# The last pair of a transformer block in two halves: from head sums to stored output one half of the tokens at a time

## The edit

For the last pair alone the chain from the head sums on is issued per half i, with instructions and semaphores of its own (`t_...`). The sums of half 1 go from GpSimd to VectorE, as do the product with the expert weights and the last residual sum. The transposes and products use the banks `ps_m`, `ps_s`, `ps_o` of the attention beside `ps_d`. Half 0 begins in parts 13 to 15 of the last pair's own step. Each half is stored by itself. `whole(p)` is true for all pairs but the last, and stands where `on(p)` stood for the old chain. The half-wise functions that are left out here are the old ones with a slice of one half.

```diff
+        last = pairs - 1
+        def whole(pair):
+            return 0 <= pair < last
+        t_up = (ps_o[0], ps_d[0])
+        t_gate = (ps_o[1], ps_m[0])
...
 # SyncE
+            for i in range(2):
+                sp.wait_ge(t_res_done, i + 1)
+                sp.dma_start(out_pairs[last, :, i, :], x_res[:, last_r, i, :]).then_inc(stored, 16)
...
 # TensorE
+            def tail_project_out(i):
+                pe.wait_ge(t_oT_split, i + 1)
+                for kk in range(CH):
+                    mm = split_mm(ps_m[1][:, wide(i)], (oT_hi[:, kk, half(i)], oT_lo[:, kk, half(i)]),
+                                  w(1536 + kk * DIM, DIM), kk == 0, kk == CH - 1)
+                mm.then_inc(t_attn_done, 1)
...
+            def tail():
+                tail_o_transposed(1)
+                tail_g_transposed(0)
+                down(last - 1, 0)
+                tail_project_out(1)
+                tail_gate_logits(0)
+                tail_experts_up(0, 0)
+                tail_experts_up(0, 1)
+                tail_g_transposed(1)
+                down(last - 1, 1)
+                tail_gate_logits(1)
+                tail_experts_up(1, 0)
+                tail_experts_transposed(0)
+                tail_experts_up(1, 1)
+                tail_down(0)
+                tail_experts_transposed(1)
+                tail_down(1)
...
+                    if t == 13 and p == last:
+                        tail_o_transposed(0)
+                    if t == 15 and p == last:
+                        tail_project_out(0)
+                    if t == 2 and p == pairs:
+                        tail()
...
 # ScalarE
+            def tail():
+                tail_o_copy(1)
+                tail_modulated(0)
+                tail_exp(0)
+                tail_tanh(0)
+                tail_modulated(1)
+                tail_exp(1)
+                tail_tanh(1)
+                tail_s_copy(0)
+                tail_s_copy(1)
...
+                    if t == 13 and p == last:
+                        tail_o_copy(0)
...
 # VectorE (next_of_tail: the next operation waits until this one has ended)
+            def tail_sum():
+                dve.wait_ge(norm_done, 8 * pairs)
+                dve.wait_ge(oT_done, last)
+                o = o_grp
+                next_of_tail(nc.vector.tensor_tensor(o[:, :, 0:2, :], o[:, :, 0:2, :], o[:, :, 2:4, :], ALU.add))
+                next_of_tail(nc.vector.tensor_tensor(o_sum[:, 1, :, :], o[:, :, 0, :], o[:, :, 1, :], ALU.add))
+                nc.vector.tensor_tensor(o_sum[:, 1, :, :], o_sum[:, 1, :, :], o[:, :, 4, :],
+                                        ALU.add).then_inc(osum_done, 1)
...
+            def tail_gated_v(i):
+                dve.wait_ge(t_s1_done, i + 1)
+                dve.wait_ge(t_uv_done, 2 * i + 2)
+                next_of_tail(nc.vector.tensor_tensor(s_act[:, i, :], s_act[:, i, :], t_gate[i][:, :], ALU.mult))
+                nc.vector.tensor_tensor(s_act[:, i, :].rearrange("p (e r) -> p e r", e=NEXP),
+                                        s_act[:, i, :].rearrange("p (e r) -> p e r", e=NEXP),
+                                        view(wexp[:, i, 0:1], [(1, NEXP), (0, RANK)]),
+                                        ALU.mult).then_inc(t_s3_done, 1)
...
+            def tail():
+                tail_o_low(1)
+                tail_g_low(0)
+                tail_attn_out(1)
+                tail_stats(1)
+                tail_top_two(0)
+                tail_norm(1)
+                tail_weights(0)
+                tail_gated_u(0)
+                tail_gated_v(0)
+                tail_g_low(1)
+                experts_out(last - 1, last - 1)
+                tail_top_two(1)
+                tail_gated_u(1)
+                tail_weights(1)
+                tail_s_low(0)
+                tail_gated_v(1)
+                tail_out(0)
+                tail_s_low(1)
+                tail_out(1)
...
+                    if t == 14 and p == last:
+                        tail_o_low(0)
+                    if t == 15 and p == last:
+                        tail_attn_out(0)
+                        tail_stats(0)
+                    if t == 1 and p == pairs:
+                        tail_sum()
+                        tail_norm(0)
+                    if t == 2 and p == pairs:
+                        tail()
...
 # GpSimd
+                    if t == 1 and p == pairs:
+                        for i in range(2):
+                            tail_inv_std(i)
+                    if t == 13 and p == last:
+                        add_bias(last, last_r)
```

More of the change, by code:

```diff
@@ L285, in adaln_block @@
         x1_done = sem("x1_done")
+        t_oT_done = sem("t_oT_done")
+        t_oT_evac = sem("t_oT_evac")
+        t_oT_split = sem("t_oT_split")
+        t_attn_done = sem("t_attn_done")
+        t_attn_evac = sem("t_attn_evac")
+        t_x1_done = sem("t_x1_done")
+        t_var = sem("t_var")
+        t_rs_done = sem("t_rs_done")
+        t_ln2_done = sem("t_ln2_done")
+        t_gT_done = sem("t_gT_done")
+        t_g_full = sem("t_g_full")
+        t_g_evac = sem("t_g_evac")
+        t_g_split = sem("t_g_split")
+        t_lg_done = sem("t_lg_done")
+        t_dlt_done = sem("t_dlt_done")
+        t_ed_done = sem("t_ed_done")
+        t_uv_done = sem("t_uv_done")
+        t_th_done = sem("t_th_done")
+        t_s1_done = sem("t_s1_done")
+        t_s3_done = sem("t_s3_done")
+        t_sT_done = sem("t_sT_done")
+        t_sT_evac = sem("t_sT_evac")
+        t_sT_split = sem("t_sT_split")
+        t_down_done = sem("t_down_done")
+        t_res_done = sem("t_res_done")
+        own_tail = sem("own_tail")
         own_ln1 = sem("own_ln1")
@@ L300, in on, with half, wide @@
             return not isinstance(pair, int) or 0 <= pair < pairs
+        last = pairs - 1
+        last_r = last % 2
+        def whole(pair):
+            return 0 <= pair < last
+        def half(i):
+            return slice(i * P, (i + 1) * P)
+        def wide(i):
+            return slice(i * DIM, (i + 1) * DIM)
+        t_up = (ps_o[0], ps_d[0])
+        t_gate = (ps_o[1], ps_m[0])
         def done(pair):
@@ L440, in step @@
                     maxima(p + 1, (u + 1) % RING, 0)
-                if on(p - 2):
+                if whole(p - 2):
                     wait_apart(sp, res_done, p - 1, settled)
@@ L465, in _ @@
             run_steps(sp, step)
-            sp.wait_ge(stored, 16 * pairs)
+            for i in range(2):
+                sp.wait_ge(t_res_done, i + 1)
+                sp.dma_start(out_pairs[last, :, i, :], x_res[:, last_r, i, :]).then_inc(stored, 16)
+            sp.wait_ge(stored, 16 * (pairs + 1))
             sp.wait_ge(v_out, 16 * pairs)
@@ L530, in down @@
                 if i == 0:
-                    bank_left(p, (oT_split, done(p + 1)))
+                    bank_left(p, (oT_split, min(done(p + 1), last)))
                 for e in range(4):
@@ L714, in own_transposed, with tail_o_transposed @@
                                     own_sb[:, n % 2, :], ident[:, :]).then_inc(own_back, 1)
+            def tail_o_transposed(i):
+                pe.wait_ge(osum_done, 2 * last + i + 1)
+                pe.wait_ge(max_done, 16 * pairs)
+                for k in range(CH):
+                    mm = nc.tensor.transpose(ps_m[0][:, (2 * i + k) * P:(2 * i + k + 1) * P],
+                                             o_sum[:, i, k * HP:(k + 1) * HP, :].rearrange("p h c -> p (h c)"),
+                                             ident[:, :])
+                mm.then_inc(t_oT_done, 1)
@@ new lines, in tail_project_out, with tail_g_transposed @@
+            def tail_project_out(i):
[4 more added lines that the diff above has]
+                mm.then_inc(t_attn_done, 1)
+            def tail_g_transposed(i):
+                pe.wait_ge(t_ln2_done, i + 1)
+                pe.wait_ge(exp_done, 16 * pairs)
+                for k in range(CH):
+                    mm = nc.tensor.transpose(ps_s[0][:, (2 * i + k) * P:(2 * i + k + 1) * P],
+                                             xn2[:, i, k * P:(k + 1) * P], ident[:, :])
+                mm.then_inc(t_gT_done, 1)
@@ new lines, in tail_gate_logits, with tail_experts_up @@
+            def tail_gate_logits(i):
+                pe.wait_ge(t_g_evac, i + 1)
+                for kk in range(CH):
+                    mm = nc.tensor.matmul(ps_s[1][:, i * NEXP:(i + 1) * NEXP], g32[:, kk, half(i)],
+                                          gatew[:, kk, :], start=(kk == 0), stop=(kk == CH - 1))
+                mm.then_inc(t_lg_done, 1)
+            def tail_experts_up(i, n):
+                pe.wait_ge(t_g_split, i + 1)
+                if i == 0:
+                    pe.wait_ge(norm_done, 8 * pairs)
+                elif n == 0:
+                    pe.wait_ge(s2_done, 2 * last)
+                else:
+                    pe.wait_ge(t_oT_split, 2)
+                for kk in range(CH):
```

(187 more changed lines are left out.)

## The computation

```python
# x: 8 sequences of 2048 tokens, 256 channels; 16 heads of 16; segments of 128 tokens
h = layernorm(x) * (1 + ca) + sa
q, k, v = h @ Wq + bq, h @ Wk + bk, h @ Wv + bv
out = attn(q, k, v)                              # within a segment
for n in (s - 2, s - 1, s + 1, s + 2):           # neighbours: every fourth key, weight 1/4
    out += attn(q, k[n][::4], v[n][::4]) / 4
x = x + ga * (out @ Wo + bo)
h = layernorm(x) * (1 + cb) + sb
top2, w = top_k(h @ gate_w, 2), softmax(...)     # 8 experts of rank 64
s = silu(h @ Wu) * (h @ Wv)                      # all experts
x = x + gb * sum_over_top2(w * (s @ Wo_expert))
```

## Baseline

| what | us |
|---|---|
| time, median of 3 (2504.13 to 2510.98) | 2508.51 |
| profiled execution: its own time / its span | 2506.25 / 2504.5 |
| TensorE busy / VectorE busy / ScalarE busy / GpSimd busy | 2439.1 / 2110.0 / 1650.6 / 1224.2 |
| last normalised head sum begins | 2467.99 |
| three sums of the groups on GpSimd, begin of the first, of the last | 2468.56, 2470.71 |
| output projection of the last pair, begin | 2473.56 |
| second norm of the last pair, begin on VectorE | 2480.14 |
| its gate logits, begin | 2483.36 |
| its last product with the gate branch, begin | 2490.48 |
| its down projection, begin; gated result on VectorE | 2495.11; 2499.78 |
| its last residual sum on GpSimd, begin | 2500.54 |

### Profiler output for the unedited kernel

The page is one execution under the profiler, slowest core; times in us unless marked ns, Lnnn a source line. Parts: engine busy times, 40 slices in busy tenths (PEclk is TensorE's granted clock), DMA queues, the critical chain, the costliest instruction groups (busy, mean ns, idle before and its releaser), DMA issues.

```text
span 2504.5 us, 69348 instructions
## 1 busy us (share of the span) xinstructions
PE 2439.1 (97%) x25064; PEld 2177.9 (87%) x25064; DVE 2110.0 (84%) x5471; ACT 1650.6 (66%) x3559; POOL 1224.2 (49%) x1235
## 2 busy tenths in 40 slices
PE   4899999999999999999999999999999999999997
PEld 4788898898898898889889889889889889889886
DVE  5678888888888888888888888888888888888884
ACT  4466666666676676666667666666666666666652
POOL 4345455455455455455455455445445545545432
PEclk8689999999999999999999999999999999999999
DMA  8544654554654654653553564464464464464410
GB/s 157 86 73 79 101 77 82 102 79 79 103 82 78 100 85 78 97 89 77 94 89 79 92 97 72 90 99 73 87 100 76 85 101 77 83 101 77 73 40 24
DMA packets 226866, 213.69 MB, mean 85 GB/s; under 512 B 47184, under 2 KB 217816, under 8 KB 226528
## 3 DMA queue, kind: packets, MB, share of 16 engines
q1 hardware_dynamic: 226528, 209.26, 49.6%
HBM read 80.90 MB, written 22.37 MB: 41 GB/s over the span
## 4 chain that ended last, share of the span: by engine, by line
PE 94%; DVE 2%; DMA 1%; POOL 1%; issue 1%; SPq 1%; ACT 0%; POOLq 0%; DVEq 0%; ACTq 0%
PE ps_o L695 18%; PE ps_d L478 14%; PE ps_d L479 12%; PE ps_d L480 12%; PE ps_o L706 6%; PE ps_s L675 5%; PE ps_m L655 5%; PE ps_s L677 5%; PE ps_m L657 4%; PE ps_d L618 3%; PE ps_d L558 3%; PE ps_o L713 2%; PE ps_o L699 2%; PE ps_d L610 2%; PE ps_d L589 1%; PE ps_d L524 1%
## 5 line engine op out<-in xcount | busy, mean ns | idle before, releaser
L1056 DVE TENSOR_REDUCE mx<-ps_m 128x16 f32<-128x512 f32 x1024 | 698.8, 683 | 51.4 <-PE ps_m L657 46.8
L829 ACT ACTIVATE probs<-ps_s 128x512 f32<-128x512 f32 x1024 | 592.9, 592 | 156.6 <-PE ps_s L677 153.5
L695 PE MATMUL ps_o<-v_blk,probs 128*128 128x68 f32 x4096 | 660.8, 279 | 1.9 <-DVE o_grp L1074 1.1
L695 PEld LDWEIGHTS ps_o<-v_blk,probs 128*128 128x128 f32 x4096 | 555.3, 194 | 2.7 <-issue 1.5
L655 PE MATMUL ps_m<-KS,QS 96*128 96x128 bf16 x2048 | 345.9, 222 | 18.3 <-ACT KD L809 16.7
L675 PE MATMUL ps_s<-QS,KS 106*128 106x128 bf16 x2048 | 349.3, 224 | 2.0 <-DMA QS<-mT 2.0
L1306 POOL TENSOR_TENSOR s_act<-s_act,wexp 128x512 f32<-128x512 f32 x128 | 133.5, 1043 | 443.9 <-DVE wexp L1139 281.7
L657 PE MATMUL ps_m<-KD,QS 96*128 96x128 bf16 x2048 | 341.5, 220 | 0.0
L677 PE MATMUL ps_s<-QS,KD 106*128 106x128 bf16 x2048 | 341.1, 220 | 0.0
L675 PEld LDWEIGHTS ps_s<-QS,KS 106*128 106x128 bf16 x2048 | 190.5, 100 | 94.8 <-issue 81.6
L1074 DVE TENSOR_TENSOR o_grp<-ps_o,rsum 128x320 f32<-128x320 f32 x512 | 251.6, 491 | 17.5
(11 more groups left out here) (139 smaller groups left out, 6537.6 us busy)
## 6 DMA issues: line engine op xcount, KB each, us to landing
KS<-parts SPq DMA_DIRECT2D x384, 128.0 KB, 4.7
QS<-parts SPq DMA_DIRECT2D x384, 128.0 KB, 6.2
gates<-g_scr SPq DMA_DIRECT2D x64, 384.0 KB, 3.7
v_dil<-v_scr SPq DMA_DIRECT2D x256, 68.0 KB
x_in<-in_L_attn_x_dram SPq DMA_DIRECT2D x64, 256.0 KB, 4.2
x_res<-in_L_attn_x_dram SPq DMA_DIRECT2D x64, 256.0 KB, 2.7
out_dram<-x_res SPq DMA_DIRECT2D x64, 256.0 KB, 4.7
QS<-mT SPq DMA_DIRECT2D x256, 20.0 KB
```

What stands on the lines that cost most here:

```text
L695: mm = nc.tensor.matmul(bank[:, at:at + 4 * VW], pr[:, 1, :], v_blk[:, i, k * HP + j, :, :].rearrange("p g w -> p (g w)"), start=True, sto ...
L829: nc.scalar.activation(probs[:, t % PROBS, :, :, :].rearrange("p k n q -> p (k n q)"), ps_s[t % 2][:, :], ACT.Exp).then_inc(exp_done, 1)
L1056: nc.vector.tensor_reduce(mx[:, i, j, :, :].rearrange("p k s -> p (k s)"), ps_m[t % 2][:, :].rearrange("p (s n) -> p s n", n=ND), AX_X, AL ...
```

## On the chip

The kernel needs nearly the same time, 0.49% less.

The changed kernel takes 2492.85 us, median of six runs (2490.11 to 2497.39), against 2504.74 us for six runs of the old one: ratio 0.9951, interval 0.9934 to 0.9968, so 11.9 us or 0.49% less. The profiled execution, one of the six, took 2494.72 us with a span of 2492.6 us.

What follows compares the result with a forecast made beforehand. The prediction took TensorE to bound the steady part, but the drain to be a chain of waits with no engine full. Its terms summed to 29.1 us against 36.0, 6.9 less, giving 2501.6 us, range 2496.5 to 2506.0.

Steps and rivals of the forecast that it cites:

- The start of half 0 in the loop step ahead of the drain: Steps 13 to 15: a half projection on TensorE and about 2 us of VectorE should start half 1's path 1.0 us later.
- The drain after that: From the end of the last normalised head sum to the end, along half 1's path: forecast 28.1 us.
- sums on VectorE: Drain: three sums leave GpSimd, where they take 2.9 us; VectorE should need 1.6 us.
- transposed, split, projected: Drain: transposing, splitting and projecting half 1 behind half of the earlier pair's down projection, 4.0 us.
- residual, statistics, norm: Drain: half 1's residual, statistics, power on GpSimd and norm, with half 0's top two between, 3.4 us.
- low part behind half 0's gates: Drain: half 1's low part, waiting behind half 0's weights and gates on VectorE, 4.2 us.
- weights, other half's low part, two products: Drain: weights, the other half's low part and two products, 3.8 us.
- transposes, copy, low part: Drain, ahead of the down projection: transposes, copy and low part, 2.7 us.
- down projection: Drain: 12 passes between full and half rate, 2.0 us.
- store: End of the drain: the store takes as long as in the old kernel, 2.7 us.
- The step that failed: Claim that only the drain, 36.0 us from the last normalised head sum's end, and the three steps ahead can move.
- The way to the other side: TensorE at half rate over 24 up-projection passes (4.8 us), 3 us more stalls in steps 13 to 15: 2509.4 us.

## Looking back

### Why the drain's sum came out and the time did not

The time fell from 2504.74 to 2492.85 us, by 11.9. In the traces 7.2 of this are the change's, and 4.7 stand in the first 190 us, where no changed instruction has run.

The main cause of the change's part is that the last pair's chain runs in two halves, so that one half's TensorE work and waits lie under the other's VectorE work. From the begin of the last normalised head sum to the end (the drain) the old kernel needed 36.5 us, the changed one 27.1. With the halves kept and the last pair's sums, weightings and residual sums put back on GpSimd it was 29.2 us; with these operations moved to VectorE and the halves together it was 36.6 us, as their order on VectorE and TensorE's clock took back what they gained. So about 7.3 us come from the halves, of which 2.2 are paid ahead of the drain. The 2.1 us of the moves once there are halves are less sure: three executions of the changed kernel's instructions took 27.1, 27.3 and 28.4 us. The part of these 2.1 us that every trace shows is the sums, which end 3.1 us after the last head sum on GpSimd and 1.6 on VectorE. Going by halves also brought more PSUM banks, half 0's early begin and a store for each half; no run takes these apart.

**The start of half 0 in the loop step ahead of the drain, put at 1.0 us: it cost 2.2.** The stretch from the first finished residual sum to the last normalised head sum is 2280.53 to 2280.56 us in three kernels with the old chain and 2282.75 to 2282.79 in four executions with halves, so the cost is the change's, and sure. TensorE waits 1.06 us for GpSimd's last sum of half 0, then spends 0.43 on its transposes and six passes of 0.12 us on its projection: 2.2. The forecast had the added work and too little of the wait: the transposes were put where the sums were not ready, and the up projection of the earlier pair, which stands behind them, began only after them.

**The drain after that, put at 28.1 us: it took 26.6.** Both figures count from the end of the last normalised head sum, 0.5 us behind its begin. The terms of the forecast sum along half 1's path, and what the trace has for them:

| term | forecast | measured |
|---|---|---|
| sums on VectorE | 1.6 | 1.6 |
| transposed, split, projected | 4.0 | 4.6 |
| residual, statistics, norm | 3.4 | 3.0 |
| low part behind half 0's gates | 4.2 | 3.7 |
| up projection, tanh, gate | 2.9 | 3.5 |
| weights, other half's low part, two products | 3.8 | 3.2 |
| transposes, copy, low part | 2.7 | 2.2 |
| down projection | 2.0 | 1.7 |
| two products | 0.8 | 0.9 |
| store | 2.7 | 2.1 |

That VectorE becomes the engine in the way was right: from 2472.2 to 2484.3 us the chain is almost wholly its own. The down projection ran at full clock (0.12 us a pass of 256 columns) and not between the rates, and the store of 128 KB took 2.1 us where the 256 KB of before took 2.7. That the sum came out is partly luck, as the errors cancel: with the later start 28.8 us were spent for 29.1 forecast, a net gain of 7.2 us for 6.9. With the same instructions and the new semaphores declared behind the old ones, half 0's down projection fell to 0.21 us a pass and the drain, counted in the same way, took 27.9 us.

**The step that failed: only the drain and the steps ahead of it can move, and all else stays at 2508.51 us.** The time came out at 2492.85 us, under the range of 2496.5 to 2506.0 and 8.8 below the 2501.6 forecast. Of this 3.8 us are the base: six runs of the old kernel had a median of 2504.74, and the three that the forecast started from had spread over 6.9 us themselves. The rest is almost all the start: in the trace of the changed kernel the first finished residual sum (the end of the first pair) stood 4.7 us earlier, in instructions that are the old ones. The old instructions with only idle semaphores declared had it 4.1 us earlier too and were not faster (2508.86 us, ratio 1.0014); the change's own instructions with their semaphores declared elsewhere had it 1.9 us earlier. So no part of the changed chain made it.

GpSimd's timeline tells where the 4.7 us arise, by a sum of head groups and the first weighting, in the old kernel and then in the changed one:

```profile
146.14 1.28 POOL L1291 TENSOR_TENSOR o_grp<-o_grp 128x512 f32<-128x512 f32 x1 [5.89 <-DVE o_grp L1074]
...
159.02 1.04 POOL L1306 TENSOR_TENSOR s_act<-s_act,wexp 128x512 f32<-128x512 f32 x1 [9.99 <-DVE wexp L1139]
```

```profile
145.50 1.28 POOL L1599 TENSOR_TENSOR o_grp<-o_grp 128x512 f32<-128x512 f32 x1 [5.56 <-DVE o_grp L1255]
...
154.28 1.04 POOL L1614 TENSOR_TENSOR s_act<-s_act,wexp 128x512 f32<-128x512 f32 x1 [5.86 <-DVE wexp L1320]
```

The changed kernel is 0.6 us ahead at the first and 4.7 at the second, so 4.1 us arise in this one stretch, and the granted clock is what differs in it. Busy time by stretch (span, then TensorE, its loads, VectorE, ScalarE, GpSimd; then the granted clock, DMA share and GB/s), in the old kernel, then in the changed one:

```profile
120.00:140.00 20.00, 18.41 (x174) 16.91 (x174) 12.19 (x32) 10.90 (x24) 13.80 (x14) 0.82 0.35 55
140.00:160.00 20.00, 19.63 (x127) 16.18 (x128) 12.30 (x38) 9.49 (x22) 3.96 (x5) 0.66 0.57 94
146.00:154.00 8.00, 8.00 (x40) 6.49 (x40) 3.07 (x14) 3.02 (x8) 2.73 (x3) 0.50 0.52 126
160.00:180.00 20.00, 19.40 (x213) 17.93 (x211) 17.17 (x36) 13.73 (x31) 11.47 (x13) 1.00 0.13 32
```

```profile
120.00:140.00 20.00, 18.09 (x165) 16.60 (x164) 11.65 (x32) 10.44 (x24) 13.33 (x13) 0.80 0.37 58
140.00:160.00 20.00, 19.81 (x181) 16.72 (x182) 17.01 (x44) 12.14 (x27) 4.68 (x5) 0.91 0.55 91
146.00:154.00 8.00, 8.00 (x68) 6.39 (x68) 5.95 (x24) 3.63 (x9) 2.27 (x3) 1.00 0.50 124
160.00:180.00 20.00, 19.40 (x210) 18.10 (x208) 16.92 (x43) 14.07 (x30) 12.99 (x14) 1.00 0.40 60
```

From 140 to 160 us TensorE, busy nearly all of the time in both, was granted 0.66 of its clock in the one and 0.91 in the other, and did 127 and 181 groups of matmuls. From 146 to 154 us it was busy throughout, at half clock in the old kernel and at full clock in the changed one. (The Trainium skill, "TensorE: Matmul & The Clock Gate", Part 1, says that the half clock is the default state and that activity releases it. The rows agree that the clock rose while TensorE was busy; when it rose differs by execution, here by at least the 8 us of that row.) The seven traces agree: the stretch between these two operations took 8.8 and 8.7 us in the two executions of the unaltered change, 12.7 to 13.0 in four others, and 11.7 with the idle semaphores, where 2.9 us of the earlier start stand ahead of this stretch; what made those is not shown.

What stays open is why the clock rose sooner. The changed kernel, run once more, took 2496.31 us (ratio 0.9956, start early again at 182.69), with its semaphores declared last 2498.9 us (ratio 0.9966, start at 185.54). Over these three sets the gain is 11.9, 10.1 and 7.5 us; the traces give the chain itself 7.2 us against the old kernel's trace, and 9.2 against the one trace of the old chain whose up projection met the half clock. For the program's layout speaks that the two traces of the unaltered change start alike within 0.03 us; for luck, that the kernel with the moves alone, whose trace has the latest start of all (189.68), took 2495.25 to 2508.62 us in ten executions. The runs do not settle it.

**The way to the other side, half clock over the up projections and 3 us more of stalls, did not come.** All up projections of the changed kernel's drain ran at 0.23 us a pass of 512 columns, and of the stalls 1.2 us came. The half clock did come elsewhere: twelve passes ahead of the residual, six of them the projection of half 1, took 0.21 us each instead of 0.12, some 1.1 us in the term "transposed, split, projected" (4.6 us for 4.0). In the old chain it can meet the up projections too: half 0's took 4.17 us in the execution with the idle semaphores, and 2.87 in the old kernel's.

### What to carry to other kernels

The drain of a software pipeline is a chain of latencies: cut it into halves that lie under each other before moving single operations to faster engines, and count the engine that must serve both halves as the new limit. An early part put into a busy step costs its own length (here 1.15 us) and the wait in front of it (1.06). Before a difference of half a per cent is put down to a change, split both traces at points with unchanged work (start, steady part, drain): a difference in a piece without changed operations needs a reason of its own, here the granted clock.

### What was not expected of the hardware

- The steady part repeats to hundredths of a microsecond: 2280.53, 2280.56 and 2280.54 us in three executions of three programs, while the first 190 us differ by 7 (182.69 to 189.68).
- The scatter of the time goes with the mean granted clock: runs of the changed kernel at 0.986 took 2490.11 to 2492.06 us, the one at 0.983 took 2497.39.
- TensorE was busy in all of the 8 us from 146 to 154 at half clock in the old kernel's trace; in the changed kernel's, 0.6 us ahead in the same instructions, the clock was full all through that stretch. The piece between two unchanged operations around it took 12.9 us in the one and 8.8 in the other.
- The same 12 passes of an up projection in the drain took 2.87 us in one execution and 4.17 in another, with six passes at about 0.43 us and the others at 0.23 in the slower one.
